# Two cross attentions: one ring of four banks, an order for each engine, scores on row tiles, loops written out

## The edit

In both cross attentions the rings of two become one ring of four banks for `out0`, `turn`, `q`, `pT`, `pv` and `out`, and each engine gets its own order from a table of places in tiles. The block-diagonal key tensor goes: each head's scores are a matmul of 32 rows by 77 columns, four heads on four row tiles, into four banks, one for each row tile. `x` has three buffers instead of two in `d`, and the row sums have three instead of two. The loops on the engines (in `a`, `d`, `m` and `g`) become Python loops, so that all iterations are written out in the program, with counts that are constants.

```diff
         def iterations(eng, body):                      # project_qkv
-            with eng.Fori(0, CHUNKS - 1) as it:
+            for it in range(0, CHUNKS - 1):
                 body(it, False)
             body(CHUNKS - 1, True)
...
 # context_keys
-            pool.memset(kblk[:], 0.0).then_inc(zeroed, 1)
...
             for c in range(KC):
                 dve.wait_ge(filled, 2 * KC + c + 1)
-                for h in range(GROUP):
-                    r = slice(h * DH, (h + 1) * DH)
-                    out = kblk[r, :, c, h * CTX:(h + 1) * CTX]
-                    src = psum[r, c, 0:BATCH * CTX].rearrange("p (b n) -> p b n", b=BATCH)
...
+                out = keys[:, :, c, :]
+                src = psum[:, c, 0:BATCH * CTX].rearrange("p (b n) -> p b n", b=BATCH)
...
-def attention_order(first):
...
+CROSS_PLACES = {
+    True: {
+        "pe": {"scores": (0, 0), "pT": (2.15, 0.09), "pv": (2.87, 0), "out": (3.49, 0), "turn": (-3.41, 0.11),
+               "q": (-2.41, 0.55), "out0": (-6.25, 0.31)},
+        "act": {"exp": (0.79, 3.72), "pT": (2, 0.09), "pv": (2.72, 0), "turn": (-3.56, 0.11), "q": (-2.61, 0.55),
+                "split": (-7.95, 0)},
...
+    False: {
+        "pe": {"scores": (0, 0), "pT": (2.13, 0.21), "pv": (2.94, 0), "out": (3.6, 0), "turn": (-3.12, 0.01),
+               "q": (-2.17, 0.54)},
...
+def cross_order(first):
...
+    def in_order(places):
+        events = []
+        for kind, (place, step) in places.items():
+            for i in range(BATCH * CHUNKS if kind in BY_HALF else BATCH * CHUNKS * TILES):
+                for j in range(KC if kind in BY_PART else 1):
+                    events.append((i * (TILES if kind in BY_HALF else 1) + place + step * j, kind, i, j))
+        return [event[1:] for event in sorted(events)]
...
 # cross_attention
-        RING = 2
-        PREP_BANKS, ATT_BANKS, S_BANK = 0, RING, 2 * RING
+        RING, S_BANK = 4, 4
...
+        ring = [e for e in order["pe"] if e[0] in VECTOR_READS + SCALAR_READS]
+        slot = {e: n for n, e in enumerate(ring)}
...
+        def bank_of(e):
+            return psum[:, slot[e] % RING, :]
...
-                    for c in range(KC):
-                        last = pe.matmul(psum[:, S_BANK + c, 0:GW], qT[s][:, c, t * P:(t + 1) * P],
-                                         kblk[:, s, c, :], start=True, stop=True)
-                    last.then_inc(scores_filled.sem, 1)
...
+                    for c in range(KC):
+                        for h in range(GROUP):
+                            r = slice(h * DH, (h + 1) * DH)
+                            last = pe.matmul(psum[:, S_BANK + h, c * CTX:(c + 1) * CTX], qT[s % 2][r, c, t * P:(t + 1) * P],
+                                             keys[r, s % 2, c, :], start=True, stop=True)
+                    last.then_inc(scores_filled, 1)
...
 # vector engine
-                    scores = psum[:, S_BANK:S_BANK + KC, 0:GW].rearrange("p g (h n) -> p g h n", h=GROUP)
-                    by_head = row_max[:].rearrange("p (g h) -> p g h", g=KC)
+                    scores = psum[:, S_BANK:S_BANK + GROUP, 0:KC * CTX].rearrange("p h (g n) -> p h g n", g=KC)
+                    by_head = row_max[:].rearrange("p (g h) -> p h g", g=KC)
...
 # mlp, on every engine
-            with pe.Fori(1, N - 1) as it:
+            for it in range(1, N - 1):
                 body(it, False)
```

More of the change, by code:

```diff
@@ L886, in _ @@
             weights.ready(dve)
-            dve.wait_ge(emptied, 2 * KC + KC * GROUP + BATCH)
+            dve.wait_ge(emptied, 3 * KC + BATCH)
         @block.tensor
@@ new lines @@
+BY_HALF = ("split", "out0", "n1", "n2", "turn", "q", "residual", "load_oT", "load_xin", "load_x", "load_y", "store")
+BY_PART = ("out0", "n1", "n2", "turn", "q", "pT")
+CROSS_PLACES = {
[4 more added lines that the diff above has]
+                "split": (-7.95, 0)},
+        "dve": {"scores": (0.01, 0), "soft": (1.27, 0), "pv": (2.92, 0), "out": (3.32, 0), "turn": (-3.37, 0.11),
+                "split": (-7.03, 0), "out0": (-6.34, 0.31), "n1": (-6.2, 0.31), "n2": (-5.63, 0.31)},
+        "pool": {"soft": (1.17, 0), "n1": (-6.23, 0.31)},
+        "sp": {"load_oT": (-10.93, 0), "load_xin": (-9.31, 0), "store": (6.42, 0)},
+    },
+    False: {
+        "pe": {"scores": (0, 0), "pT": (2.13, 0.21), "pv": (2.94, 0), "out": (3.6, 0), "turn": (-3.12, 0.01),
+               "q": (-2.17, 0.54)},
+        "act": {"exp": (0.72, 15.32), "pT": (1.93, 0.21), "pv": (2.74, 0), "turn": (-3.32, 0.01),
+                "q": (-2.21, 0.54)},
+        "dve": {"scores": (0.45, 0), "soft": (1.45, 0), "pv": (2.98, 0), "out": (3.8, 0), "turn": (-3.2, 0.01),
+                "n2_out": (4.68, 0)},
+        "pool": {"soft": (1.59, 0), "residual": (2.14, 0), "out": (3.98, 0)},
+        "sp": {"load_x": (-11.07, 0), "store": (7.78, 0), "load_y": (-0.12, 0)},
+    },
+}
@@ new lines, in cross_order @@
+def cross_order(first):
[6 more added lines that the diff above has]
+        return [event[1:] for event in sorted(events)]
+    return {engine: in_order(places) for engine, places in CROSS_PLACES[first].items()}
@@ L1012, in cross_attention @@
         psum = ctx.enter_context(nc.psum_tensor(f"{name}_psum", [P, BANKS, 512], F32))
-        RING = 2
-        PREP_BANKS, ATT_BANKS, S_BANK = 0, RING, 2 * RING
[L1016 to L1034, removed]
+        RING, S_BANK = 4, 4
+        order = cross_order(first)
+        VECTOR_READS, SCALAR_READS = ("out0", "turn", "pv", "out"), ("q", "pT")
+        ring = [e for e in order["pe"] if e[0] in VECTOR_READS + SCALAR_READS]
@@ new lines, in cross_attention, with nth @@
+        slot = {e: n for n, e in enumerate(ring)}
+        filled, read_by_vector, read_by_scalar = sem("filled"), sem("read_by_vector"), sem("read_by_scalar")
+        read = {e: (read_by_vector, n + 1) for n, e in enumerate([e for e in order["dve"] if e[0] in VECTOR_READS])}
+        read.update({e: (read_by_scalar, n + 1) for n, e in enumerate([e for e in order["act"] if e[0] in SCALAR_READS])})
+        def nth(engine, kind):
+            return {e[1:]: n for n, e in enumerate([e for e in order[engine] if e[0] == kind])}
@@ new lines, in cross_attention, with before @@
+        turn_nth = nth("act", "turn")
+        norm_nth = nth("dve", "n1" if first else "out")
+        norm_end_nth = nth("dve", "n2" if first else "n2_out")
+        def bank_of(e):
+            return psum[:, slot[e] % RING, :]
+        def before(engine, a, b):
+            if a in order[engine] and b in order[engine]:
+                assert order[engine].index(a) < order[engine].index(b), (engine, a, b)
+        for T in range(N):
+            before("pe", ("pT", T - PBUF, KC - 1), ("scores", T, 0))
+            before("act", ("pv", T - 1, 0), ("pT", T, 0))
+            before("pe", ("out", T - 2, 0), ("pv", T, 0))
@@ new lines, in cross_attention @@
+        for h in range(HALVES):
+            before("act", ("q", h - 2, KC - 1), ("split", h, 0))
+            before("act", ("q", h - 2, KC - 1), ("turn", h, 0))
+            before("pe", ("out0", h, KC - 1), ("turn", h, 0))
+            before("pe", ("scores", (h - 1) * TILES - 1, 0), ("q", h, 0))
+            for t in range(TILES):
+                before("dve", ("out", (h - XBUF) * TILES + t, 0), ("out0", h, t))
+                before("dve", ("n2", h - 1, t), ("n1", h, t))
+                before("dve", ("n2_out", (h - 1) * TILES + t, 0), ("out", h * TILES + t, 0))
@@ L1044, in cross_attention @@
[L1044 to L1050, removed]
+            oT_loaded, xin_loaded, oT_hi, oT_lo = sem("oT_loaded"), sem("xin_loaded"), sem("oT_hi"), sem("oT_lo")
+        else:
+            x_loaded, y_loaded = [sem(f"x_loaded{i}") for i in range(2)], [sem(f"y_loaded{i}") for i in range(2)]
+            residual = sem("residual")
@@ L1051, in cross_attention @@
+        norm_steps, veps_made, rstd_made, normed = sem("norm_steps"), sem("veps_made"), sem("rstd_made"), sem("normed")
+        scores_filled, scores_emptied, exped = sem("scores_filled"), sem("scores_emptied"), sem("exped")
+        soft_steps, inverted, probs_made = sem("soft_steps"), sem("inverted"), sem("probs_made")
+        stored = [sem(f"stored{i}") for i in range(YBUF)]
+        params = sem("params")
         N_PARAMS = len(vectors) + (0 if first else 1)
         block = ctx.enter_context(nc.Block())
-        PREPARING = ("split", "out0", "turn", "q")
@@ L1056, in cross_attention @@
[L1056 to L1066, removed]
@@ L1068, in is_prep, with past @@
-        def is_prep(e):
-            return e[0] in PREPARING or (first and e[0] in ("n1", "n2"))
-        def run(eng, prepare, attend):
-            for kind, _, s, j in start:
-                prepare(0, kind, s, j)
-            def body(it, last):
-                for e in order:
-                    if is_prep(e):
-                        kind, ahead, s, j = e
-                        if not (last and ahead):
-                            prepare(it + 1 if ahead else it, kind, s, j)
```

(231 more changed lines are left out.)

239 lines of the change are left out of this document (45 added, 194 removed).

## What the kernel has to compute

```python
def block0(x, c):                            # L0
    q = ln(x, g_sa, b_sa)
    q = q + mha(q, q, q, sa_wq, sa_wk, sa_wv, sa_wo)      # self-attention, 2048 keys
    q = ln(q, g_qca, b_qca)
    k, v = ln(c, g_kca, b_kca), ln(c, g_vca, b_vca)
    q = q + mha(q, k, v, ca_wq, ca_wk, ca_wv, ca_wo)      # cross attention, 77 keys
    return q + relu(ln(q, g_out, b_out) @ w1.T + b1) @ w2.T + b2
def block1(x, c):                            # L1
    o = mha(x, c, c, Wq, Wk, Wv, Wo) + biases             # cross attention, 77 keys
    return ln(x + o)
# mha: softmax(q k^T / sqrt(32)) v for each head, then @ wo.T
```

## Baseline

| what | value |
|---|---|
| time, median of 3 runs | 3954.55 us (3950.14 to 3957.28) |
| the profiled execution's own time | 3953.24 us |
| its span in the trace | 3951.4 us |
| mean granted TensorE clock in it | 0.966 |
| PE busy | 3638.8 us (92%) |
| PE weight loads busy | 2370.6 us (60%) |
| DVE (VectorE) busy | 2420.2 us (61%) |
| ACT (ScalarE) busy | 1604.7 us (41%) |
| POOL (GpSimd) busy | 1976.6 us (50%) |

### Its profile

The page is one execution under the profiler, slowest core; times in us unless marked ns, Lnnn a source line. Parts: engine busy times, 40 slices in busy tenths (PEclk is TensorE's granted clock), DMA queues, the critical chain, the costliest instruction groups (busy, mean ns, idle before and its releaser), DMA issues. The chain is left out here.

```text
span 3951.4 us, 51919 instructions
## 1 busy us (share of the span) xinstructions
PE 3638.8 (92%) x19968; PEld 2370.6 (60%) x19968; DVE 2420.2 (61%) x3817; ACT 1604.7 (41%) x2905; POOL 1976.6 (50%) x557
## 2 busy tenths in 40 slices
PE   7997999999999999999995799886999999968887
PEld 6883444444444444444442577764888888856665
DVE  5546777777777777777752565654434443236666
ACT  2211666666666666666663233333211111123433
POOL 0002999999999999999994122211000100013233
PEclk9996999999999999999997899998999999989999
DMA  5545102020202012020002110102200000031111
GB/s 208 205 189 132 28 15 65 20 65 22 65 16 61 22 34 54 15 65 20 22 6 93 45 65 32 53 22 78 80 22 22 22 21 22 11 130 56 42 52 43
DMA packets 115665, 221.09 MB, mean 56 GB/s; under 512 B 5725, under 2 KB 22109, under 8 KB 112402
## 3 DMA queue, kind: packets, MB, share of 16 engines
q1 hardware_dynamic: 110962, 209.59, 17.1%
q10 hardware_dynamic: 4512, 8.91, 0.7%
HBM read 134.08 MB, written 83.89 MB: 55 GB/s over the span
## 5 line engine op out<-in xcount | busy, mean ns | idle before, releaser
L546 POOL TENSOR_TENSOR b_added<-b_added,b_probs 128x2048 f32<-128x2048 f32 x320 | 1467.0, 4584 | 62.3 <-ACT b_probs L712 24.7
L725 DVE TENSOR_REDUCE b_part_max<-b_psum 128x1 f32<-128x512 f32 x2048 | 1253.3, 682 | 387.5 <-PE b_psum L613 382.5
L712 ACT ACTIVATE b_probs<-b_psum 128x512 f32<-128x512 f32 x2048 | 1043.3, 617 | 670.6 <-PE b_psum L628 657.2
L613 PE MATMUL b_psum<-b_k_stack,b_q_stack 96*128 96x512 f32 x2048 | 886.5, 440 | 46.1 <-DMA b_k_stack<-k_hi_scratch 26.4
L628 PE MATMUL b_psum<-b_q_stack,b_k_stack 98*128 98x512 f32 x2048 | 796.2, 408 | 6.7 <-ACT b_probs L712 3.8
L613 PEld LDWEIGHTS b_psum<-b_k_stack,b_q_stack 96*128 96x128 f32 x2048 | 393.8, 192 | 447.8 <-DVE b_part_max L725 193.3
L638 PE MATMUL b_psum<-b_probs,b_v 128*32 128x512 f32 x4096 | 506.7, 601 | 0.0
L628 PEld LDWEIGHTS b_psum<-b_q_stack,b_k_stack 98*128 98x128 f32 x2048 | 387.1, 189 | 164.7 <-ACT b_probs L712 124.4
L1601 ACT ACTIVATE m_relu<-m_psum,m_b 128x512 f32<-128x512 f32 x128 | 88.3, 690 | 542.7 <-PE m_psum L115 535.5
L1514 POOL TENSOR_TENSOR m_rstd<-m_veps,minus_half 128x4 f32<-128x4 f32 x8 | 11.6, 1447 | 572.7 <-DVE m_veps L1629 572.7
L1660 DVE CAST m_hidden_hi<-m_relu 128x512 fp32r<-128x512 f32 x128 | 54.4, 425 | 346.5 <-ACT m_relu L1601 346.5
(11 more groups left out here) (209 smaller groups left out, 5300.0 us busy)
## 6 DMA issues: line engine op xcount, KB each, us to landing
b_q_stack<-q_hi_scratch SPq DMA_DIRECT2D x64, 256.0 KB, 4.4
b_k_stack<-k_hi_scratch SPq DMA_DIRECT2D x16, 1024.0 KB, 13.1
a_xin<-x ACTq DMA_DIRECT2D x8, 1024.0 KB, 9.4
xn_scratch<-a_xn SPq DMA_DIRECT2D x8, 1024.0 KB, 6.1
q_hi_scratch<-a_qThi SPq DMA_DIRECT2D x8, 1024.0 KB, 4.0
q_lo_scratch<-a_qTlo SPq DMA_DIRECT2D x8, 1024.0 KB, 6.1
k_hi_scratch<-a_kThi SPq DMA_DIRECT2D x8, 1024.0 KB, 4.2
k_lo_scratch<-a_kTlo SPq DMA_DIRECT2D x8, 1024.0 KB, 8.8
```

The source lines that it names most:

```text
L546: pool.tensor_tensor(total, first_term, probs[g % PBUF][:], ALU.add).then_inc(adds, 1)
L613: pe.matmul(psum[:, UNIT_BANKS + n % UB, :], qst[s % QBUF][0:STACK, h, t * P:(t + 1) * P], kst[b][0:STACK, h, c * 512:(c + 1) * 512], star ...
L712: act.activation(probs[g % PBUF][:, h, :], psum[:, SCORE_BANKS + n % SB, :], ACT.Exp, scale=SCALE).then_inc(exped, 1)
L725: dve.tensor_reduce(part_max[s % 2][:, u // CHUNKS, u % CHUNKS:u % CHUNKS + 1], psum[:, UNIT_BANKS + n % UB, :], AX.X, ALU.max).then_inc(u ...
```

## On the chip

Faster: a run takes 4.4% less time than it did.

The changed kernel takes 3781.18 us (median of 4 runs, 3778.69 to 3784.52) against 3954.3 us before. The ratio is 0.9563, with a 95% interval of 0.9547 to 0.9580. It is 173 us faster, inside the range of the prediction and beyond its 3830 us.

What follows compares the result with a forecast made beforehand. TensorE was taken to set the pace in both cross attentions. Row tiles 88 us, idle time 40, less 10 for VectorE, plus 7 for loops and key block make 125 us: 3830 us, between 3765 and 3915 us 8 times in 10.

Steps and rivals of the forecast that it cites:

- Scores on row tiles: Both cross attentions: score matmuls fall from 2.18 to 0.8 us in each of 64 tiles, 88 us off TensorE.
- Idle time: Both cross attentions: of 39 and 42 us TensorE idles, four shared banks and per-engine orders give back about half, 40 us.
- 10 us taken off for VectorE coming closer: Cross attentions: VectorE's unchanged 8 to 10 us a tile then stand closer to TensorE's, so 10 us less gain.
- 7 us for loops and the smaller key block: Written-out loops and the smaller key block together give perhaps 7 us; the MLP stretch gains next to nothing.
- The way to the other side: Cross-attention scores: 32 pieces in series take 4.2 us a tile, kernel ends near 4040 us; slower given 0.09.

## Looking back

### Why the prediction was right

**The size and side of the result.** The prediction said 3830 us, 3765 to 3915; the kernel took 3781.18 us against 3954.3 us. TensorE set the pace in both cross attentions, and the gain lies there: 169 of the 174 us between the two traces. The direction, the busiest engine and both sources of gain were right, but not their sizes. The sum gave 88 of 125 us to the row tiles and 30 us to the schedule (40 for idle time, less 10); measured were 54 us and 119 us. The two errors have opposite signs, and that the total came within 50 us of the forecast is partly luck.

**Main cause.** The schedule of the cross attentions carries the larger part. With the score matmuls of before put back into the changed kernel it took 3835.49 us, so own orders and shared ring with their buffers give 119 us without any row tile (against 3954.92 us, the median of the kernel before in those measurements). With row tiles in place, giving all engines the old common order costs 83 us (3864.57 us), splitting the four banks into two rings of two costs 67 us (3848.36 us), and both together 157 us (3938.44 us). In the first cross attention, TensorE's idle time from the first to the last score matmul falls from 50.3 us to 5.2 us, and its clock rises from 0.96 to 1.00.

**Scores on row tiles, said to be 88 us off the busiest engine.** The mechanism was right: row groups overlap as column groups do, and a tile's scores take 1.06 us in place of 2.18 us (0.8 us had been forecast). The worth was mis-sized, and it isn't one number. It is 54 us in the new schedule, and 5 us (3950.24 against 3954.92 us) when put alone into the kernel before. So with the row tiles first, the schedule behind them is worth 169 us. In the kernel before, the time taken off TensorE turned into longer waits and a lower granted clock: in the second cross attention, idle time rose from 43.5 to 57.8 us and the clock fell from 0.99 to 0.92. A saving on the busiest engine does not reach the end where that engine waits, tile by tile, for others that run no faster.

**Idle time, of which half, 40 us, was to come back.** This is the term that was sized worst. The prediction read 81 us of idle time in two stretches; from the first to the last scores of both cross attentions there were 93.8 us, and 62 us of them came back. With the scores of before put back into the changed kernel, these stretches are 98 us shorter than in the kernel before: 67 us of idle time and 31 us of TensorE's busy time. The second part the prediction did not count. The clock of the first cross attention is in it, which rose from 0.96 to 1.00: 464 us at 0.96 are about 19 us of full speed lost, by estimate. In the second the clock fell from 0.99 to 0.96, by the same estimate some 10 us the other way. What else made up the 31 us stays open.

The waits named were the right ones: with the common order and the row tiles, transposes of the probabilities in the second cross attention wait 18.1 us for a bank with two rings of two, and 3.4 us with one ring of four. In the first cross attention idle time could go almost entirely. In the second 26.4 us are left, of which 9.4 us are value products that wait for the bank of a transpose of x, in the ring of four. Draining the tiles in each iteration is part of what the old common order costs, but it was not tried apart from the rest of that order.

**10 us taken off for VectorE coming closer.** Little of such a term is seen. In the first cross attention TensorE is busy 99% of the time. In the second VectorE is busy 79% of the stretch and TensorE idles 26.4 us, but with the scores of before put back, which leaves VectorE more time, it idles 23.0 us. So at most 3 us come from the shorter scores; the rest belongs to the placing of the work there.

**7 us for loops and the smaller key block.** The loops give nothing that can be measured: written out alone, 3956.98 against 3954.92 us. The step from the MLP's end to the first matmul of the second cross attention is 2.8 us shorter, and goes back to its old 41.8 us with the block-diagonal keys.

**The way to the other side, row groups that don't overlap.** The trace excludes it: 32 pieces in 1.06 us, where 4.2 us had been reckoned for pieces in series.

### What to carry to other kernels

Before a part of the busiest engine's work is made shorter, see what that engine waits for between the parts: here the short scores gave 5 us behind two rings of two in a common order, and 54 us once own orders and four shared banks had taken the waits away. Kinds of work with different readers can share one ring, so that a slow reader of one kind has more steps before its bank is wanted again; and each engine can have the order that suits it, across the borders of the iterations. Read the granted clock beside the idle time of TensorE: where it falls behind a gap, the gap is paid a second time.

### What the runs showed of the hardware

Small matmuls in four row groups go by at the pace of those in four column groups: 32 pieces of 32 rows and 77 columns take 1.06 us, 32 pieces of 128 columns in column groups 1.01 us. So the number of pieces, not their columns, seems to set the pace at this size; no run changed the columns alone.

Short waits came before a lower clock: two windows of 5 us in which TensorE was still busy for 2.71 and 3.01 us, with the row tiles alone in the kernel before, were each followed by one at 0.50. With the row tiles, the common order and two rings of two the clock was 0.92 to 0.94 in both cross attentions. The changed kernel has the same short scores and 1.00 in the first, so short scores alone do not lower the clock. Nor does the sum of idle time tell it: in the second cross attention the kernel before idled 43.5 of 380 us at 0.99, and the changed kernel 26.4 of 326 us at 0.96. How the gaps have to lie for the clock to fall, no run here shows.
